# A transformer layer with attention and a routed FFN: the FFN one group later, and the tail regrouped

## The edit

The FFN of chunk f runs in unit f + 1, so that unit 0 has only the transposes of chunk 0 (from slot 42), and unit 31 has chunk 30, then H0 to H3 of chunk 31 and W0 and W1 of the last batch. S0 and S1 of chunk 31 and W2 and W3 come after the last unit. The output projections of a batch stand two, one, one and none in the units of the next (one, two, one, none before). The casts and differences of the second-layer weights move to g == 1, those of the first-layer weights to g == 0. In the first stage TensorE no longer waits for the router's bias, and VectorE copies the bias ahead of the statistics of block 1.

```diff
-        WO_AT = [["W0"], ["W1", "W2"], ["W3"], []]
+        WO_AT = [["W0", "W1"], ["W2"], ["W3"], []]
         def parts_of(u):
-            b, g = u // NG, u % NG
-            first = ["P"] if u == 0 else []
-            wo = WO_AT[g] if b else []
-            nxt = ["T"] if u + 1 < U else []
-            return first + ["H0", "H1", "H2", "H3"] + wo + ["S0"] + nxt + ["S1"]
-        USES = [(u, k) for u in range(U) for k in parts_of(u)] + [(U, f"W{r}") for r in range(4)]
+            if u == 0:
+                return [(0, "T")]
+            wo = [(u, k) for k in WO_AT[u % NG]] if u // NG else []
+            f = u - 1
+            mine = [(f, f"H{r}") for r in range(4)] + wo + [(f, "S0"), (u, "T"), (f, "S1")]
+            return mine + ([(u, f"H{r}") for r in range(4)] + [(U, "W0"), (U, "W1")] if u == U - 1 else [])
+        LAST = [(U - 1, "S0"), (U - 1, "S1"), (U, "W2"), (U, "W3")]
+        USES = [key for u in range(U) for key in parts_of(u)] + LAST
...
-        FFN0 = 35
+        CHUNK0 = 42
...
+            if u == 0:
+                return parts, [WORK["T"] if slot == CHUNK0 else 0 for slot in range(NS * HG)]
...
+        def w2_slots(b):
+            return ((5, 8, 9, 12), (6, 9, 10, 13)) if b else ((2, 4, 6, 8), (3, 5, 9, 13))
...
@@ sync @@
                 if 0 < u < U - 1:
-                    s, v = f_end(chunk_use(u))
+                    s, v = f_end(chunk_use(u - 1))
                     sp.wait_ge(s, v)
...
-                    if u == 0:
-                        sp.wait_ge(w1_split, 4)
-                        load_w2(0)
-                if g == 1 and b + 1 < B:
+                if g == 2 and b + 1 < B:
                     sp.wait_ge(w2_split, 4 * (b + 1))
                     load_w1(b + 1)
...
-                if g == NG - 1 and b + 1 < B:
-                    sp.wait_ge(w1_split, 4 * (b + 2))
-                    load_w2(b + 1)
+                if g == 0:
+                    sp.wait_ge(w1_split, 4 * (b + 1))
+                    load_w2(b)
@@ gpsimd @@
                 if k[0] == "S":
-                    pool.wait_ge(added, add_done(ADD[(u, k)] - 1))
+                    same = ADD[(u, k)] - (1 if (u, k) == (U - 1, "S1") else 0)
+                    pool.wait_ge(added, add_done(same - 1))
...
                     if u == U:
-                        add_wo(B - 1, r, add_done(ADD[(U - 1, "S1")]))
+                        add_wo(B - 1, r, add_done(ADD[(U - 1, "S1")] if r > 1 else ADD[(U, k)] - 1))
...
-            for r in range(4):
-                if r == 2:
-                    low_att(B - 1, 1, 1)
-                part(U, f"W{r}")
+            part(U - 1, "S0")
+            low_att(B - 1, 1, 1)
+            part(U - 1, "S1")
+            part(U, "W2")
+            part(U, "W3")
@@ scalar @@
-            for r in range(4):
-                if r == 2:
-                    high_att(B - 1, 1, 1, 64 + 64 * U)
-                part(U, f"W{r}")
+            high_att(B - 1, 1, 1, 64 + 64 * U)
+            part(U, "W2")
+            part(U, "W3")
@@ vector @@
-            statistics(1, 1, 1)
             dve.wait_ge(s_load, 16 * 4)
             dve.wait_ge(c_bias, 1)
             nc.vector.tensor_copy(biasT[:, :], bL[:, 0:9 * MH]).then_inc(c_bias, 1)
+            statistics(1, 1, 1)
...
             for st in range(4):
                 attend(U - 1, NG - 1, 1, st)
+            for r in range(2):
+                part(U - 1, f"S{r}")
@@ tensor @@
             pe.wait_ge(rw1_lo, 1)
-            pe.wait_ge(c_bias, 2)
...
             av_step(U - 1, NS - 1, NG - 1)
-            for r in range(4):
-                part(U, f"W{r}", 0, WORK["W"])
+            for n, k in LAST:
+                part(n, k, 0, WORK[k[0]])
```

More of the change, by code:

```diff
@@ L296, in chunk_use @@
         def chunk_use(u):
-            return USE[(u - 1, "T")] if u else USE[(0, "P")]
+            return USE[(u, "T")]
         ringF = banks[6:8]
@@ L322, in layer_kernel @@
         APART = 1000
-        WORK = {"P": 4, "T": 4, "M": 1, "H": 12, "S": 24, "W": 12}
+        WORK = {"T": 4, "M": 1, "H": 12, "S": 24, "W": 12}
         def widths(slot):
@@ L344, in plan @@
             parts = parts_of(u)
-            total = sum(WORK[k[0]] for k in parts)
+            total = sum(WORK[k[0]] for _, k in parts)
+            if u == 0:
+                return parts, [WORK["T"] if slot == CHUNK0 else 0 for slot in range(NS * HG)]
             own, others = [], []
@@ L353, in plan @@
                 others.append(max(vec, 0.8 + 2.2 * n2 / 256))
-            first = FFN0 if u == 0 else 0
-            if u == 0:
-                total -= WORK["P"]
             level = 0.0
             while True:
-                fill = [max(0, round(max(o, level) - w)) if slot >= first else 0
-                        for slot, (o, w) in enumerate(zip(others, own))]
+                fill = [max(0, round(max(o, level) - w)) for o, w in zip(others, own)]
                 if sum(fill) >= total:
@@ L368, in plan @@
                 extra -= cut
-            if u == 0:
-                fill[FFN0 - 2] += WORK["P"]
             return parts, fill
@@ L375, in schedule @@
             parts, fill = plan(u)
-            m_at = {k: a for k, a in M_AT.items() if k == "M1" or u + 1 < U}
+            m_at = {(u, k): a for k, a in M_AT.items() if k == "M1" or u + 1 < U}
             slots, ends, k, done = [], dict(m_at), 0, 0
@@ L380, in schedule @@
                 while room and k < len(parts):
-                    n = min(room, WORK[parts[k][0]] - done)
+                    n = min(room, WORK[parts[k][1][0]] - done)
                     got.append((parts[k], done, done + n))
@@ L384, in schedule @@
                     room -= n
-                    if done == WORK[parts[k][0]]:
+                    if done == WORK[parts[k][1][0]]:
                         ends[parts[k]] = slot
@@ L397, in after @@
         def after(u, slot, kinds, lag):
-            return [k for k, z in SCHEDULE[u][1].items() if k[0] in kinds and slot == z + lag]
+            return [key for key, z in SCHEDULE[u][1].items() if key[1][0] in kinds and slot == z + lag]
         def unended(u, kinds, lag):
-            return [k for k, z in SCHEDULE[u][1].items() if k[0] in kinds and NS * HG <= z + lag]
+            return [key for key, z in SCHEDULE[u][1].items() if key[1][0] in kinds and NS * HG <= z + lag]
         def att_value(b, gg, c):
@@ L576, in _ @@
                     load_disp(u + 1, (u + 1) % 2)
-                if g == 0:
-                    if u:
-                        s, v = f_end(USE[(u - 1, "S1")])
+                if g == 1:
+                    if b:
+                        s, v = f_end(USE[(u - 2, "S1")])
                         sp.wait_ge(s, v)
@@ L773, in _ @@
                         low_w(0, W1_LOW.index(slot), w1_hi, w1_split, w1h, w1l)
[L774 to L785, removed]
+                    for key in after(u, slot, "W", 1):
+                        part(*key)
+                    for key in after(u, slot, "H", 2):
+                        part(*key)
+                    for key in after(u, slot, "S", 2):
+                        part(*key)
+                    if g == 1 and slot in w2_slots(b)[1]:
+                        low_w(b, w2_slots(b)[1].index(slot), w2_hi, w2_split, w2h, w2l)
+                    if g == 0 and b:
+                        w = slot - SCHEDULE[u][1][(u - 1, "H3")] - 4
+                        if 0 <= w < 8 and w % 2 == 0:
+                            low_w(b, w // 2, w1_hi, w1_split, w1h, w1l)
                     if g == 0 and b and slot == 27:
@@ L789, in _ @@
                         low_att(b, (g - 1) // 2, 1 - g % 2)
[L790 to L793, removed]
-            for r in range(4):
-                if r == 2:
-                    low_att(B - 1, 1, 1)
-                part(U, f"W{r}")
+                for key in unended(u, "H", 2):
+                    part(*key)
+                for key in unended(u, "S", 2):
+                    part(*key)
+                for key in unended(u, "W", 1):
+                    part(*key)
+            part(U - 1, "S0")
[3 more added lines that the diff above has]
+            part(U, "W3")
             pool.wait_ge(added, add_done(len(ADDS) - 1))
@@ L889, in part @@
                 b = u // NG
-                if k in ("P", "T"):
+                if k == "T":
                     act.wait_ge(f_ready, f_full(u, k))
@@ L928, in _ @@
                     exps(u, slot // HG, slot % HG)
[L929 to L935, removed]
+                    for key in after(u, slot, "THW", 1):
+                        part(*key)
+                    for key in after(u, slot, "H", 2):
+                        high_h(*key)
+                    if g == 0 and b:
+                        w = slot - SCHEDULE[u][1][(u - 1, "H3")] - 3
                         if w == 0:
-                            act.wait_ge(f_ready, f_full(u, "H3"))
-                        high_w(b + 1, w, w1_ld, w1_hi, w1h)
+                            act.wait_ge(f_ready, f_full(u - 1, "H3"))
```

(53 more changed lines are left out.)

## The program it belongs to

```python
xn = layernorm(x)                                    # x: 8 x 1024 x 256
# causal attention, 16 heads of 16
q, k, v = split(xn @ w_qkv)
attn = softmax(where(causal, q @ k.T / sqrt(256), -1e30)) @ v
attn = attn @ w_o
# routed FFN: 8192 tokens, 8 experts, best 2 of each token, 1024 places per expert, hidden 1024
logits = relu(xn @ rw1 + rb1) @ rw2 + rb2
vals, ids = top_k(logits, 2); probs = softmax(vals)
pos = place of the token in its expert (running count); keep = pos < 1024
disp[ids, pos] += xn * keep
h  = relu(disp @ ew1[e] + eb1[e])
eo = h @ ew2[e] + eb2[e]
ffn = sum over the 2 choices of eo[ids, pos] * probs * keep
out = x + attn + ffn
```

## Where the time went without the edit

| | before |
|---|---|
| median of 3 runs (lowest to highest) | 1801.89 us (1798.61 to 1805.55) |
| the profiled execution: its time, its span | 1805.22 us, 1803.5 us |
| TensorE (PE) matmuls busy | 1720.1 us, 95% of the span |
| VectorE (DVE) busy | 1383.7 us, 77% |
| ScalarE (ACT) busy | 1157.9 us, 64% |
| GpSimd (POOL) busy | 825.0 us, 46% |
| the chain that ended last | 82% PE, 5% DVE, 3% DMA, 3% ACT |
| PE waits before the first router matmul, for the bias | 2.4 us, once |
| PE waits for the low half of the second-layer weights (unit 0) | 3.3 us, once |
| PE waits for the dispatched rows xd (L1429) | 2.3 us, in three |
| PE waits for the low half of the attention output (after the last unit) | 7.1 us, once |

### One profiled run, no edit

How to read it: one execution, slowest core, us unless ns; L and a number is a source line. 1 busy time by engine, 2 the same in 40 slices (tenths; PEclk the granted TensorE clock), 3 DMA queues, 4 the chain that set the end, 5 groups by cost and what they waited for, 6 DMA issues and landing times.

```text
span 1803.5 us, 35679 instructions
## 1 busy us (share of the span) xinstructions
PE 1720.1 (95%) x12065; PEld 1100.4 (61%) x12065; DVE 1383.7 (77%) x4047; ACT 1157.9 (64%) x2425; POOL 825.0 (46%) x822
## 2 busy tenths in 40 slices
PE   6995999998899999999999999999999999999996
PEld 5874877774455566556555665665565556556654
DVE  6654788766588888888888888888888888888871
ACT  4542545455576777776777677776776677677764
POOL 5652555555433543443444434443533444344443
PEclk9997999998899999999999999999999999999998
DMA  9676555445144555455454545454555445444512
GB/s 323 220 170 200 174 177 167 151 140 142 46 104 68 105 80 103 79 96 95 77 92 75 101 75 101 78 106 77 98 95 96 86 69 101 75 89 78 89 28 36
DMA packets 158598, 196.76 MB, mean 109 GB/s; under 512 B 26619, under 2 KB 133507, under 8 KB 158288
## 3 DMA queue, kind: packets, MB, share of 16 engines
q1 hardware_dynamic: 134192, 172.63, 42.4%
q0 software_dynamic: 24224, 21.85, 8.1%
HBM read 112.80 MB, written 93.91 MB: 115 GB/s over the span
## 4 chain that ended last, share of the span: by engine, by line
PE 82%; DVE 5%; DMA 3%; ACT 3%; issue 3%; SPq 2%; POOL 1%; DVEq 0%; ACTq 0%; POOLq 0%
PE bank L1270 20%; PE bank L1402 15%; PE bank L1423 14%; PE bank L1304 13%; PE bank L1274 6%; PE bank L1275 5%; PE bank L1276 5%; DVE bank L1121 2%; DMA xd<-disp 2%; PE bank L1366 2%; SPq L470 2%; DMA xb<-in_L_attn_x_dram 1%; ACT pt L880 1%; ACT hf L899 1%; PE bank L1283 1%
## 5 line engine op out<-in xcount | busy, mean ns | idle before, releaser
L880 ACT ACTIVATE pt<-bank 128x512 f32<-128x512 f32 (+3 forms) x1536 | 746.0, 493 | 395.1 <-PE bank L1402 367.8
L1121 DVE CUSTOM_DVE_ANT_0 bank<-bank,causal 128x128 f32<-128x128 f32 (+3 forms) x1024 | 502.8, 498 | 180.1 <-PE bank L1304 166.1
L1402 PE MATMUL bank<-qs,ks 98*128 98x512 bf16 (+3 forms) x1536 | 519.3, 338 | 11.2 <-ACT pt L880 6.7
L1304 PE MATMUL bank<-ks,qs 96*128 96x512 bf16 (+3 forms) x1536 | 503.0, 330 | 15.3 <-DVE mxA L1121 6.6
L1124 DVE TENSOR_REDUCE mxB<-bank 128x1 f32<-128x512 f32 x512 | 348.6, 688 | 49.4 <-PE bank L1304 42.6
L1402 PEld LDWEIGHTS bank<-qs,ks 98*128 98x128 bf16 x1536 | 148.6, 97 | 305.8 <-ACT pt L880 217.3
L704 POOL TENSOR_SCALAR_AFFINE_SELECT pt<-pt 128x512 f32<-128x512 f32 x256 | 168.8, 660 | 353.0 <-ACT pt L880 352.7
L1423 PE MATMUL bank<-pt,vh 128*32 128x512 f32 (+3 forms) x3072 | 329.3, 501 | 0.6 <-POOL pt L704 0.6
L726 POOL TENSOR_TENSOR hl<-hf,hh 128x512 fp32r<-128x512 f32 x128 | 163.8, 1279 | 132.3 <-ACT hh L923 132.3
L1304 PEld LDWEIGHTS bank<-ks,qs 96*128 96x128 bf16 x1536 | 150.3, 99 | 50.4 <-DVE mxA L1121 16.9
L1270 PE MATMUL bank<-w2h,hl 128*128 128x256 f32 x512 | 178.4, 348 | 0.0
(11 more groups left out here) (156 smaller groups left out, 3107.5 us busy)
## 6 DMA issues: line engine op xcount, KB each, us to landing
qk_parts<-qst SPq DMA_DIRECT2D x64, 384.0 KB, 2.6
ks<-qk_parts SPq DMA_DIRECT2D x192, 128.0 KB, 4.4
qs<-qk_parts SPq DMA_DIRECT2D x192, 128.0 KB, 7.1
v_ones<-vst SPq DMA_DIRECT2D x64, 256.0 KB
wstage<-in_L_ffn_ew_dram SPq DMA_DIRECT2D x16, 1024.0 KB, 8.5
vh<-v_ones SPq DMA_DIRECT2D x32, 512.0 KB, 3.7
disp<-fill SPq DMA_DIRECT2D x8, 1088.0 KB, 11.9
xd<-disp SPq DMA_DIRECT2D x32, 272.0 KB, 8.6
```

What stands on the lines that cost most here:

```text
L880: nc.scalar.activation(pt[s % 2][:, j, 0:nq], bS2[j % 2][:, 0:nq], ACT.Exp, scale=RS).then_inc(exp_done, 1)
L1121: nc.vector.tensor_tensor_reduce(bank, bank, causal[:, 512 - nk:512], 1.0, LOWEST, ALU.add, ALU.max, accum_out=dst).then_inc(s1_max, 1)
L1304: o = mm(bank[:, 0:nk], qs[g][0:KR, qt // 4, j, P * (qt % 4):P * (qt % 4 + 1)], ks[g][0:KR, kc, j, 0:nk], start=True, stop=True)
L1402: o = mm(bank[:, 0:nq], ks[g][0:KR + MROWS, kt // 4, j, P * (kt % 4):P * (kt % 4 + 1)], qs[g][0:KR + MROWS, c, j, q0 - 512 * c:512], start ...
```

## Measured

The kernel needs nearly the same time, 0.45% more.

The changed kernel is slower: 1811.02 us (median of 8 runs, 1806.51 to 1813.28) against 1802.22 (8 runs, 1798.61 to 1805.87), a ratio of 1.0045 with a 95% interval of 1.0032 to 1.0058. The profiled execution took 1811.27 us, its span was 1809.5.

A forecast was written before the change was run, and what follows sets the result against it. TensorE was taken to set the pace in the units, with time changing only at the two ends: 1801.9 - 18 + 8.6 + 1 - 2 - 1 = about 1790.5 us, range 1783 to 1799.

The forecast's parts named there:

- The middle: Units between the two ends: TensorE sets the pace, nearly all passes are moved, not removed, so time stays as it is.
- Unit 0: First unit's last twelve slots: without the FFN, 26.4 us falls to some 8 to 9, saving about 18 us.
- The last unit: Unit 31: 72 more passes at 0.12 us on an already busy TensorE, costing 8.6 us.
- The tail: After the last exp: S0 and S1 fill a wait but bring two scattered adds into the chain; 0 to 2 us more.
- serial adds: Adds behind W0 and W1 hold back the last attention rows; with unit 0 saving only 8 us, about 1806 us; slower 0.05.
- The start: First stage: the 2.4 us wait for the bias goes, and about 2 us of the saving should last.
- The wait for the dispatched rows: The later load of xd takes away perhaps 1 us of waits.

## Review

### Why the prediction was wrong

The forecast was 1790.5 us, faster; the change made the kernel slower, at 1811.0. The main cause is the regrouping of the output projections: with only them put back to one, two, one, none the changed kernel takes 1792.1 us, 18.9 less, and is 10.1 us faster than the kernel before. What was wrong, point by point:

- **The middle. This is the step that failed.** The prediction argued that TensorE sets the pace in the units and that passes are only moved, so that the middle stays as it is, and put nothing for it in its sum. Units 1 to 30 took 1266.0 us for 1254.2. In the units of group 0 (44.6 us for 42.1) two projections met ScalarE's casts of the first-layer weights and GpSimd's differences (weights less their cast), which the change had also moved there. In each such unit, 1.3 us of slots 24 to 27 come from VectorE held behind GpSimd: its product of the attention with the reciprocal sums took 2.87 us for 0.42 while two of the differences ran. With only the last three of the four differences moved behind that operation, the kernel took 1802.1 us, 8.9 less. Another 1.5 us of each come from slots 16 to 19, where ScalarE has an exp of 512 columns and a cast in each slot; about 1 us of that comes with the casts alone, since these slots still took 4.0 us, for 3.0 without casts, when the projections were put back, though that unit as a whole took only 41.8. With the casts late as well the kernel took 1800.2 us; part of the gain was lost again in the new slots. By their busy shares over the span (ScalarE 64%, GpSimd 46%) both engines had room; in these slots they had none.
- **What the regroup should have given elsewhere.** Group 1 lost a projection, 12 passes of 0.12 us, and became only 0.2 us shorter. In six of its seven units of batches 1 to 7, VectorE's scaling of the expert rows now meets GpSimd's difference of the attention rows: it takes 1.44 us for 0.35, slots 36 to 39 take 4.45 (4.17 in one), and the unit 42.15 to 42.44. In the seventh, unit 9, the scaling starts 0.08 us ahead of the difference and keeps its 0.35; those slots take 3.64 and the unit 41.35. The timelines of units 9 and 13, VectorE and then GpSimd:

```profile
844.86 0.35 DVE L1235 TENSOR_SCALAR eo<-eo,wgt 128x256 f32<-128x256 f32 x1
...
1013.28 1.44 DVE L1235 TENSOR_SCALAR eo<-eo,wgt 128x256 f32<-128x256 f32 x1
```

```profile
844.94 1.40 POOL L710 TENSOR_TENSOR attl<-attc,atth 128x512 fp32r<-128x512 f32 x1
...
1013.30 1.27 POOL L710 TENSOR_TENSOR attl<-attc,atth 128x512 fp32r<-128x512 f32 x1
```

  In the kernel before, group 1 does not have this meeting (3.63 us in those slots), and group 2 has it in both kernels (4.45). That it ends the gain of group 1 is read from these units and was not tried in a run. The regroup alone, in the kernel before, made group 1 1.0 us a unit shorter and cost 4.0 us in all, against 18.9 in the changed kernel.
- **Unit 0** was right: 62.1 us fell to 45.1, 17 us for the 18 forecast, and its last twelve slots took 9.0 us for a forecast of 8 to 9.
- **The last unit** was right in its mechanism and a little too dear: 7.4 us more for the 8.6 that 72 more passes were put at, with TensorE busy 39.48 of 39.7 us.
- **The tail** was mis-sized: 3.3 us more after the last exp, not 0 to 2. GpSimd takes the adds to the output in order, and the add of W1 waited until that of W0 had landed, S0's until W1's had. The prediction named these serial adds as a way to end slower, and they do stand in the chain of waits of the changed kernel, ahead of GpSimd's work on the last attention rows (L710):

```profile
1782.53 4.08 DMA out_dram<-wob
...
1787.78 5.44 DMA out_dram<-wob
...
1795.18 1.90 POOL attl L710
```

  By the timelines they held these rows up less than the chain suggests: the rows' own load landed at 1793.4 us and ScalarE's half was ready at 1794.04, so the work at 1795.18 began 1.1 us late. Before that, GpSimd's mask behind the last exp took 1.14 us for 0.63 next to the issue of W0's add, and VectorE took up the last attention rows 2.5 us after the start of the last exp, for 1.6. No run tried these apart.
- **The start** gave nothing, where 2 us were forecast. TensorE did begin its first router matmul 2.3 us sooner (13.98 us for 16.32), and then waited 3.12 us for the normalized rows of the next block, which come at the same time as before. The two rows are TensorE's and VectorE's, in the changed kernel's timeline:

```profile
29.63 1.15 PE L1287 MATMUL bank<-ident,xn 128*128 128x128 f32 x8 [3.12 <-DVE xn L1013]
```

```profile
20.23 9.34 DVE L1013 TENSOR_SCALAR xn<-xb,mv,rstd 128x256 f32<-128x256 f32 x4 [1.67 <-POOL rstd L644]
```

  The prediction looked at the wait that ended the idle time, and not at what stood behind it. The statistics of the next block, which stood before the bias copy at 13.78 us, now start behind it, at 14.14.
- **The wait for the dispatched rows** (2.3 us in three) is gone from TensorE's list of waits, as forecast; its worth cannot be seen apart.

Put together, the forecast's terms for the two ends (-18 for unit 0, +8.6 for the last unit, +1 for the tail, -2 for the start) come to -10.4 us; the profiled executions show -5.8 (-17.0, +7.4, +3.3 and +0.5). Without the regrouped projections the change saved 10.1 us, near the 11.4 that were forecast for the whole, but that nearness is in part luck: of the 13.2 us that its profiled execution saves in span, 6.8 lie in units 1 to 30, which the forecast held unchanged. Most of them are in groups 0 and 3 (41.80 us a unit for 42.12, and 40.48 for 41.06), whose casts the change had moved; that was not tried apart.

### What to carry to other kernels

Where several engines work to fixed slots, look at a slot before putting more into it: what each engine already has there decides, not its busy share over the span. Two moves that cost little each can meet in one place, as the projections and the casts did here; before adding them up, list what both put into the same unit. And before an early wait is taken away, follow the engine to its next wait, and see whether that one moves too.

### What the runs showed of the hardware

GpSimd's work held VectorE up. VectorE's product of two tiles in SBUF, 0.42 us alone, took 2.87 when two of GpSimd's differences (subtractions of tiles in SBUF) ran one behind the other, ending within 0.3 us of the second; in unit 0 of the kernel before it took 3.23 beside three. A scaling of 256 columns, 0.35 by its median, took 1.44 beside one difference of 1.27. VectorE's maxima over 512 columns, which read PSUM, kept their 0.69 us in the same units. The Trainium skill says of this, in "SBUF — State Buffer", section "Who interferes with whom", that a VectorE instruction with two SBUF inputs contends with a GpSimd instruction that reads SBUF, and that the port pair which the two share is an exclusive lock. The traces agree, with 0.42 to 2.87 us. Here the hold went through two GpSimd instructions in a row.

GpSimd's work in the first stage seems to do the same. The normalization of the second block, four instructions, took 9.34 us (20.23 to 29.57), 8.38 of them in the first instruction, while the first block's took 1.42; GpSimd's fills of the k tiles, 7.04 us from 21.41, and a difference ahead of them cover nearly all of it:

```profile
20.18 1.29 POOL L665 TENSOR_TENSOR wol<-wos,woh 128x512 fp32r<-128x512 f32 x1
21.41 7.04 POOL L668 MEMSET ks<- 128x2048 f32 x4
```

No run took these fills away, so that they set the end of the normalization is read from the two timelines and was not tried.
